# A four-layer residual kernel: block loads, row scatter and weight splits of the start phase in another order

### What does this kernel compute?

```python
# L0: attention over the last 128 positions of a cache in blocks of 16
k_blocks = k_blocks.at[blk, :, off, :].set(k_new)   # the new rows are written first
v_blocks = v_blocks.at[blk, :, off, :].set(v_new)
scores = einsum('bghtd,bgsd->bghts', q, k_blocks[block_tables]) * SCALE
p = softmax(where(allowed, scores, -inf))
x = x + (p @ v_blocks[block_tables]) @ Wo.T
# L1, L2: per-sample 32x32 mixes
x = x + einsum('bct,bcd->bdt', x, w1[cond])
x = x + einsum('bct,bcd->bdt', x, w2[subj]) + side[subj]
# L3: FFN, every projection with an adapter picked by subj
gate = x @ Wg + (x @ Ag[i]) @ Bg[i]
up = x @ Wu + (x @ Au[i]) @ Bu[i]
h = silu(gate) * up
x = x + h @ Wd + (h @ Ad[i]) @ Bd[i]
```

### What was edited?

It reorders; the arithmetic and the sizes of all transfers stay. Tile 1's values are loaded on GpSimd right behind the turn of tile 0's values, while its keys stay behind pair 0's gathers; SyncE waits for pair 0's gathers and then scatters tile 1's values ahead of its keys. The loads of the adapter weights `a` go behind those of `b0` and `u0`, and that of `b1` stands behind tile 1's scatter, still ahead of `g1` and `u1`. GpSimd issues both halves of pair 1's gathers before it loads tile 2 (values before keys). The split of `g0` now comes first and that of `a` second; on VectorE the split of `g0` and the second residual sum change places, and on ScalarE the splits of `a` and `u0` move later.

```diff
 START_ACT = [
-    ("high", "a"), ("high", "g0"), ("exp0", 0), ("exp1", 0), ("exp0", 1), ("exp1", 1), ("pt0", 1), ("pv", 0), ("high", "b0"),
-    ("high", "u0"), ("pv", 1), ("mix", 0), ("xf", 0), ("mix", 1), ("xf", 1), ("high", "b1")]
+    ("high", "g0"), ("exp0", 0), ("exp1", 0), ("exp0", 1), ("exp1", 1), ("pt0", 1), ("pv", 0), ("high", "a"), ("high", "b0"),
+    ("pv", 1), ("mix", 0), ("high", "u0"), ("xf", 0), ("mix", 1), ("xf", 1), ("high", "b1")]
 START_DVE = [
...
-    ("first", 0), ("den0", 1), ("pt0", 0), ("prod", 0), ("den1", 1), ("pt1", 0), ("low", "g0"), ("pt1", 1), ("wo", 0), ("low", "a"),
-    ("xf", 0), ("wo", 1), ("low", "b0"), ("xf", 1), ("low", "u0")]
-START_POOL = [("den0", 0), ("den1", 0), ("den0", 1), ("den1", 1), ("gather", 0), ("load", 2), ("gather", 1)]
+    ("first", 0), ("den0", 1), ("pt0", 0), ("prod", 0), ("den1", 1), ("pt1", 0), ("pt1", 1), ("wo", 0), ("low", "g0"), ("wo", 1),
+    ("low", "a"), ("xf", 0), ("low", "b0"), ("xf", 1), ("low", "u0")]
+START_POOL = [("den0", 0), ("den1", 0), ("den0", 1), ("den1", 1), ("gather", 0), ("gather", 1), ("load", 2)]
 FIRST_ORDER = (
-    [("use", "g0"), "lora", ...
+    [("use", "a"), "lora", ...
-SPLITS = ("a", "g0", "b0", "u0", "b1", "g1", "u1", "d0", "d1", "ad", "bd")
+SPLITS = ("g0", "a", "b0", "u0", "b1", "g1", "u1", "d0", "d1", "ad", "bd")
...
             def scatter_rows(t):
-                for raw, come, out_sem, at in ((k_raw, k_in, k_out, 0), (v_raw, v_in, v_out, KH)):
+                keys, values = (k_raw, k_in, k_out, 0), (v_raw, v_in, v_out, KH)
+                for raw, come, out_sem, at in (values, keys) if t == 1 else (keys, values):
...
-            for a, src in enumerate((Ag, Au)):
-                for k in range(KD):
-                    ... (the four loads of a_raw)
             sp.wait_ge(v_out[0], 16)
             gate_up("g0", Wg, 0, lower)
             sp.wait_ge(zero_set, 2)
             mix_blocks()
-            for a, src in enumerate((Bg, Bu)):
-                sp.dma_start(b_raw[:, a * FF:(a + 1) * FF], ...).then_inc(w_in[f"b{a}"], 16)
-                if a == 0:
-                    gate_up("u0", Wu, 1, lower)
-                    scatter_rows(1)
+            adapter_rows(0, Bg)
+            gate_up("u0", Wu, 1, lower)
+            for a, src in enumerate((Ag, Au)):
+                for k in range(KD):
+                    ... (the four loads of a_raw)
+            sp.wait_ge(kv_in[1], (GB + 1) * 16)
+            scatter_rows(1)
+            adapter_rows(1, Bu)
             gate_up("g1", Wg, 0, upper)
             gate_up("u1", Wu, 1, upper)
             scatter_rows(2)
...
-            def load_blocks(t):      # keys, then values
+            def load_keys(t):        # waits for k_out[t - 1]
+            def load_values(t):      # waits for v_turned if t == 1, else for v_out[t - 1]
             pool.wait_ge(blk_ready, 1)
-            load_blocks(0)
+            load_keys(0)
+            load_values(0)
...
             pool.tensor_copy(v_laid..., v_raw...).then_inc(v_turned, 1)
+            load_values(1)
...
             for r in R:
                 prepare(r, r)
-            load_blocks(1)
+            load_keys(1)
...
                     if step[0] == "load":
-                        load_blocks(step[1])
+                        load_values(step[1])
+                        load_keys(step[1])
```

More of the change, by code:

```diff
@@ L588, in _, with adapter_rows @@
                 sp.dma_start(mix_rows[n, :, :], mix_raw[:, n, :]).then_inc(mix_out, 16)
+            sp.wait_ge(v_out[0], 16)
+            gate_up("g0", Wg, 0, lower)
+            sp.wait_ge(zero_set, 2)
+            mix_blocks()
+            def adapter_rows(a, src):
+                sp.dma_start(b_raw[:, a * FF:(a + 1) * FF], src.rearrange("n r f -> (n r) f")).then_inc(w_in[f"b{a}"], 16)
+            adapter_rows(0, Bg)
+            gate_up("u0", Wu, 1, lower)
             for a, src in enumerate((Ag, Au)):
@@ L593, in _ @@
                                  src[:, k * P:(k + 1) * P, :].rearrange("n p r -> p n r")).then_inc(w_in["a"], 16)
[L594 to L597, removed]
-            for a, src in enumerate((Bg, Bu)):
-                sp.dma_start(b_raw[:, a * FF:(a + 1) * FF], src.rearrange("n r f -> (n r) f")).then_inc(w_in[f"b{a}"], 16)
-                if a == 0:
-                    gate_up("u0", Wu, 1, lower)
-                    scatter_rows(1)
+            sp.wait_ge(kv_in[1], (GB + 1) * 16)
+            scatter_rows(1)
+            adapter_rows(1, Bu)
             gate_up("g1", Wg, 0, upper)
@@ L637, in _ @@
             pool.memset(second_bd[:, :, :], 0.0).then_inc(zero_set, 1)
-            def load_blocks(t):
[L640 to L646, removed]
+            def load_keys(t):
+                if t:
+                    pool.wait_ge(k_out[t - 1], 16 * G)
+                pool.indirect_dma_start(k_raw, None, kb.rearrange("n g o d -> n (g o d)"),
+                                        bass.IndirectOffsetOnAxis(ap=blk_i[0:BK, t:t + 1], axis=0)).then_inc(k_in, 16)
+            def load_values(t):
+                if t == 1:
+                    pool.wait_ge(v_turned, 1)
+                elif t:
+                    pool.wait_ge(v_out[t - 1], 16 * G)
+                pool.indirect_dma_start(v_raw, None, vb.rearrange("n g o d -> n (g o d)"),
+                                        bass.IndirectOffsetOnAxis(ap=blk_i[0:BK, t:t + 1], axis=0)).then_inc(v_in, 16)
             pool.wait_ge(blk_ready, 1)
-            load_blocks(0)
+            load_keys(0)
+            load_values(0)
             pool.wait_ge(cond_in, 16)
```

### What did one profiled run look like?

The page is one execution under the profiler, slowest core; times in us unless marked ns, Lnnn a source line. Parts: engine busy times, 40 slices in busy tenths (PEclk is TensorE's granted clock), DMA queues, the critical chain, the costliest instruction groups (busy, mean ns, idle before and its releaser), DMA issues.

```text
span 238.4 us, 5141 instructions
## 1 busy us (share of the span) xinstructions
PE 209.0 (88%) x2015; PEld 190.4 (80%) x2015; DVE 144.0 (60%) x489; ACT 103.3 (43%) x288; POOL 79.9 (34%) x91
## 2 busy tenths in 40 slices
PE   7998779757784959996999999899999989899995
PEld 7886659645474949995889899797989979799994
DVE  5678969788563674987337837623774643336522
ACT  2262316897451472558126523812662381123210
POOL 3613037756087622346641300677030040000000
PEclk9999999999997995999999999999999999999999
DMA  5987599879974998960797600034100000100001
GB/s 163 289 156 121 179 198 238 287 158 146 172 243 122 212 146 160 174 138 0 146 183 109 121 3 0 3 88 143 36 1 3 3 0 3 44 0 3 0 3 44
DMA packets 60633, 25.25 MB, mean 106 GB/s; under 512 B 51137, under 2 KB 57345, under 8 KB 60033
## 3 DMA queue, kind: packets, MB, share of 16 engines
q1 hardware_dynamic: 56940, 14.07, 29.5%
q0 software_dynamic: 2944, 10.23, 17.7%
q10 hardware_dynamic: 724, 0.62, 0.8%
HBM read 17.83 MB, written 7.08 MB: 105 GB/s over the span
## 4 chain that ended last, share of the span: by engine, by line
PE 47%; DVE 18%; ACT 10%; issue 9%; POOL 8%; DMA 5%; SPq 2%; POOLq 1%
PE bank L1485 31%; ACT prob L802 7%; POOL far L673 5%; DMA early<-in_kb,blk_i 3%; DVE prob L1105 3%; PE bank L1432 2%; POOL prob L686 2%; SPq L545 2%; DVE mask L1013 2%; PE bank L1271 2%; PE bank L1259 2%; PE bank L1451 1%; PE bank L1471 1%; DMA near<-table_rows,place_i 1%; DVE gs L1144 1%
## 5 line engine op out<-in xcount | busy, mean ns | idle before, releaser
L673 POOL DMA_INDIRECT far<-table_rows,place_i x32 | 32.0, 999 | 35.7 <-issue 15.4
L1485 PE MATMUL bank<-xf_high,gu_high 128*128 128x256 f32 x128 | 39.8, 311 | 3.7 <-DVE gu_low L1213 2.7
L802 ACT ACTIVATE prob<-prob,ntop,qscale 128x160 f32<-128x160 f32 x64 | 32.5, 509 | 13.9 <-DVE ntop L1111 13.9
L686 POOL TENSOR_TENSOR prob<-prob,rden 128x512 f32<-128x512 f32 x16 | 16.8, 1050 | 64.1 <-DVE rden L1117 63.9
L1485 PE MATMUL bank<-xf_low,gu_high 128*128 128x256 f32 x128 | 36.6, 286 | 0.0
L1485 PE MATMUL bank<-xf_high,gu_low 128*128 128x256 f32 x128 | 36.6, 286 | 0.0
L1485 PEld LDWEIGHTS bank<-xf_high,gu_high 128*128 128x128 f32 x128 | 24.8, 194 | 6.0 <-DVE gu_low L1213 2.9
L837 ACT ACTIVATE th<-bank 128x256 f32<-128x256 f32 x32 | 11.9, 377 | 34.8 <-PE bank L1485 34.8
L1144 DVE SCALAR_TENSOR_TENSOR gs<-th,bank 128x256 f32<-128x256 f32 x32 | 13.4, 420 | 20.6 <-ACT th L837 20.1
L1485 PEld LDWEIGHTS bank<-xf_low,gu_high 128*128 128x128 f32 x128 | 24.9, 194 | 0.1
L1485 PEld LDWEIGHTS bank<-xf_high,gu_low 128*128 128x128 f32 x128 | 24.7, 193 | 0.0
(11 more groups left out here) (227 smaller groups left out, 529.9 us busy)
## 6 DMA issues: line engine op xcount, KB each, us to landing
table_rows<-early SPq DMA_DIRECT2D x28, 144.0 KB
table_rows<-far_probs SPq DMA_DIRECT2D x2, 512.0 KB, 3.3
gu_raw<-in_Wg SPq DMA_DIRECT2D x2, 512.0 KB, 5.9
gu_raw<-in_Wu SPq DMA_DIRECT2D x2, 512.0 KB, 6.1
d_raw<-in_Wd SPq DMA_DIRECT2D x2, 512.0 KB, 5.1
out<-xs SPq DMA_DIRECT2D x8, 128.0 KB, 2.1
table_rows<-v_laid SPq DMA_DIRECT2D x1, 576.0 KB
xs<-in_x ACTq DMA_DIRECT2D x1, 512.0 KB, 5.1
```

The source lines that it names most:

```text
L673: pool.indirect_dma_start(far[r][:, s, :], None, seen, bass.IndirectOffsetOnAxis(ap=far_i[:, GB * n + s:GB * n + s + 1], axis=0)).then_inc ...
L686: pool.tensor_tensor(v, v, over(scale, 2, P), ALU.mult).then_inc(prob_ready, 1)
L802: last = act.activation(v, v, ACT.Exp, bias=ntop[r][:, j:j + 1], scale=qscale[:, n, j:j + 1], accum_out=den[r][:, j:j + 1])
L1485: last = pe.matmul(dst, w[a], x[b], start=start and n == 0, stop=stop and n == 2)
```

### What were the times without the change?

| what | us |
|---|---|
| median of 3 runs (240.31 to 242.21) | 240.43 |
| the profiled execution, its own time | 240.54 |
| its span in the trace | 238.4 |

### What was expected?

The prediction took one chain through the DMA engines (tile 1's key load, scatter, pair 1's gathers) to bound the kernel where the change acts. Net 5.1 minus 1.8, about 3.3 us faster: 237.1 us, range 234.8 to 239.8.

### Faster or slower?

Run time went up by 2.7%.

The changed kernel takes 247.66 us (median of 4 runs, 245.71 to 249.07) against 241.32 us for the kernel before, measured beside it: a ratio of 1.0271, 95% interval 1.0167 to 1.0376. The prediction was 237.1 us. The profiled execution has a span of 245.8 us, 7.4 us more than before, and a mean granted clock of 0.938 against 0.979.

A forecast was written before the change was run, and what follows sets the result against it.

The forecast's parts named there:

- gain of about 5 us at pair 1's first transposes: On TensorE: transposes start near 71 instead of 75.2 us, 4.1 us, plus another 1 us from keeping its clock.
- issued near 73.6 as before: On GpSimd: tile 2's load, now behind both halves of the gathers, keeps its issue time; its scatter moves forward little.
- Tile 1's scatter was forecast done by 59 to 60.5 us: Only four stores remain behind the landed keys, so the scatter ends then instead of 65; pair 1's gathers land 4.5 to 5.5 us earlier.
- The give-back: At the down weights' split, ScalarE, its list 5 us ahead, waits about 2 us; 1.8 us is taken off the gain.
- worst case: Pair 0's gathers start 2 us later and the down weights are late by the full 5 us: 242.5 us; slower by over 1% 0.06.
- 1 us of clock returned: At pair 1's first transposes, without the gap TensorE keeps its clock (0.86 granted in the stretch behind it): another 1 us.
- its 1 us: In setup, the second residual sum no longer waits behind two splits on VectorE; first FFN product about 1 us earlier.
- strongest way to a loss: In setup, the early values load collides with stores of tile 0 and the new rows; pair 0's gathers start 2 us later.

### Why was the prediction wrong?

The forecast was 237.1 us, 3.3 us faster, from a gain of about 5 us at pair 1's first transposes less about 2 us given back at the down weights. The changed kernel took 247.66 us against 241.32 and is 2.7% slower (1.0271, interval 1.0167 to 1.0376).

**Main cause.** The change moves one load of GpSimd, tile 2's, behind both halves of pair 1's gathers. With that order alone changed in the old kernel it took 247.27 us against 240.59, the whole loss; with that order alone put back in the changed kernel it took 239.11. The way it acts: the load is issued at 78.7 and 79.99 us instead of 73.63 and 74.91, the scatter behind it starts at 87.67 instead of 80.72, and SyncE, working its list in order, issues the down weights at 96.16 instead of 90.71. ScalarE stands 8.24 us at their split, with the copy that TensorE needs behind it, and TensorE stands 8.14 us. With the down weights' load moved ahead of that scatter, and nothing else, the kernel took 240.31 us and the stand was gone.

**The step that failed: tile 2's load "issued near 73.6 as before".** The prediction held that the move behind pair 1's ten gathers would be made up by the gathers starting earlier. In the trace tile 2's values were issued at 78.70 us and its keys, which the scatter takes first, at 79.99. Three sizes were off. Tile 1's scatter was forecast done by 59 to 60.5 us, which lets the gathers begin near 61; the first was issued at 63.51. In the changed kernel with tile 2's load put back, and in the one with the down weights moved ahead, the trace names that scatter's landing as what released the first gather, and it came at 62.05 and 62.76 us. The ten gathers then took 15.2 us to issue, where pair 0's ten had taken 12.5: single ones took up to 1.98 us, and in the old trace those of pair 1's first half had already taken 0.95 to 1.70 us. What lengthens them stays open. And the values now go ahead of the keys, which costs the keys another 1.29 us. From there the rest follows: key load 6.4 us late, scatter 7 us late, down weights 5.5 us late.

**The give-back was named but mis-sized.** The prediction said that ScalarE would wait about 2 us at the down weights' split because its list would be some 5 us ahead of a load that hardly moved. The place and the mechanism were right, the size was not. By its own numbers, a list 5 us ahead and data that had been there for about 1.5 us already give 3.5 us of wait. The wait was 8.24 us: the list was 4.7 us ahead (ready at 92.6 instead of 97.27), and the load itself had moved back by 5.45 us. Weights late "by the full 5 us" stood only in its worst case, with 6% on slower. A change that puts 6 us of issue ahead of a load whose followers had, by its own estimate, about 1.5 us to spare should have been priced by that distance first.

**The price of the clock behind a stand was left out.** The prediction counted 1 us of clock returned where the old gap of 3.06 us closes (the four transposes did go from 1.11 to 0.60 us). It did not count the same on the other side. Behind the new stand of 8.14 us TensorE ran at a granted clock of 0.50, the lower of its two levels (1.2 and 2.4 GHz), up to 107 us, and the output projection's four matmuls took 2.07 us (1.09 before). From 115.8 to 120 us it was 0.68 once more, behind a stand of 2.19 us that the old kernel also has, there without a fall of the clock. The whole stretch to the next pair took 27.60 us instead of 23.72, at 0.85 instead of 1.00. That is 3.9 us on top of the stand, in the profiled execution. The Trainium skill, in "TensorE: Matmul & The Clock Gate", section "Part 1: The HAM clock gate (the "warmup" mystery)", says that "the default state is throttled, and activity releases the throttle"; the trace agrees, with 0.50 right behind 8.14 us without work and 0.99 from 107 to 113.7 us, after TensorE had been working again.

**The gain at pair 1 came, less what the start lost.** From the first FFN product to the products that wait for the last split the stretch shrank by 4.76 us, of which 3.2 us lie ahead of the transposes; since the first FFN product came 1.19 us later, that split was reached 3.6 us earlier (85.78 instead of 89.35 us), not 5. With the down weights out of the way, the early values load was worth 3.3 us (240.31 against 243.65 us with the values late again and the keys scattered first). A trace alone would not have shown that: in the old kernel with nothing but tile 2's load moved, the same gap was closed with the values late, because TensorE arrived later in that execution.

**The setup stage did not give its 1 us.** The first FFN product was forecast 1 us earlier by the new place of the residual sum. It came at 68.11 us instead of 66.92. The first gather of pair 0 was issued at 34.54 instead of 33.11, released by the store of the new rows and no longer by the row indices. In all three kernels with the early values load the store of the new rows ended that wait (first gather at 33.70, 34.01 and 34.54 us), in all three without it the row indices did (32.94, 33.06 and 33.11). So the collision that the prediction named as its strongest way to a loss exists, and costs 0.6 to 1.4 us at that place. How much of it reaches the FFN is not shown: in the old kernel with nothing but tile 2's load moved, whose setup is the old one, the first FFN product came at 68.34 us, later than in the changed kernel. These executions differ in the granted clock in the first 60 us (0.66 to 1.00 in 15 us stretches), also between kernels with the same setup, so 1.19 us is no more than executions differ by. What the new order of the splits is worth on its own was not measured.

**What is left of the idea.** With the one order put back, the rest of the change is a gain of 0.65% (0.9935, interval 0.9890 to 0.9980), about 1.5 us and not the 3.3 us of the values load. Its profiled execution, one of the fastest of its ten, does show 3.3 us (a span of 235.1 us against 238.4); why the median shows less stays open. That order together with the down weights moved ahead was not run.

### What carries over to other kernels?

When a load moves in one engine's list, follow it through every queue that works in order behind it, to data that seems to have nothing to do with it: here GpSimd's load of cache tile 2 held SyncE's scatter, that held the FFN's down weights, those held ScalarE, and ScalarE held TensorE. For each such link read how long the data had been there before its user came; if the move is longer than the sum of those margins, its excess goes into the time, and speeding up the user at the same time shortens the margin further. A stand of TensorE is then priced with the lower clock behind it (8.14 us of stand, 3.9 us more afterwards in this trace), and a weight load that is ready early is not queued behind a scatter that waits.

### What did the runs show of the hardware?

- Issuing an indirect gather takes GpSimd 0.94 us at best, and not always: the ten of pair 1 took 15.2 us in one stretch, with single ones of 1.98 and 1.43 us, against 1.25 us each, gap included, in pair 0. Weights in flight do not explain it by themselves: pair 0's gathers took 0.94 to 0.97 us each while the `u0` weights were loaded and the DMA engines had a busy share of 0.91 (30 to 45 us of the changed kernel). The cause stays open.
- A DMA whose data and condition are ready still waits for the one ahead of it in its engine's list. The Trainium skill, "DMA: Bandwidth & Descriptors", section "Anatomy of one DMA — SWDGE (gpsimd) path", says that a wait on a semaphore "happens on the issuing sequencer before dispatch"; the runs agree, since the down weights, whose own condition had been met since about 75 us, were not issued until the scatter ahead of them in SyncE's list had been (96.16 us; 75.21 with the order turned).
- Eight scatter stores of 144 KB cost SyncE's queue 8.3 to 10.5 us of issue in these kernels, against 5.9 to 10.1 us for the key load ahead of them: a queue that carries both a scatter and weights is itself a resource to be planned.
